# Depthwise convolution of two of four attention steps: from matmuls to ScalarE and GpSimd

**Profile.** The page is one execution under the profiler, slowest core; times in us unless marked ns, Lnnn a source line. Parts: engine busy times, 40 slices in busy tenths (PEclk is TensorE's granted clock), DMA queues, the critical chain, the costliest instruction groups (busy, mean ns, idle before and its releaser), DMA issues.

```text
span 201.2 us, 4876 instructions
## 1 busy us (share of the span) xinstructions
PE 179.4 (89%) x1603; PEld 142.4 (71%) x1604; DVE 128.7 (64%) x479; ACT 107.2 (53%) x261; POOL 89.8 (45%) x129
## 2 busy tenths in 40 slices
PE   7999997999999989998999999977777999999900
PEld 3774444999999985665776885634356999999900
DVE  0967984453363286887999889988767777333300
ACT  2564872555565765422433586483735677666500
POOL 6084037777770683750000001776160577555550
PEclk9987999999999999999999999999799999999985
DMA  6999906467776533227999910111472322310000
GB/s 164 352 401 372 365 12 253 156 198 241 248 176 249 175 73 91 55 54 279 385 376 376 379 54 0 54 56 57 187 225 62 99 80 74 95 27 19 17 21 0
DMA packets 22428, 32.99 MB, mean 164 GB/s; under 512 B 2666, under 2 KB 13038, under 8 KB 22404
## 3 DMA queue, kind: packets, MB, share of 16 engines
q1 hardware_dynamic: 16224, 25.77, 36.3%
q0 software_dynamic: 2496, 4.70, 9.3%
q10 hardware_dynamic: 3684, 2.21, 3.9%
HBM read 11.38 MB, written 14.41 MB: 128 GB/s over the span
## 4 chain that ended last, share of the span: by engine, by line
PE 65%; DVE 15%; DMA 5%; issue 4%; SPq 3%; ACT 3%; POOL 1%; POOLq 1%; DVEq 0%
PE bank L1213 19%; PE bank L1200 5%; PE bank L1141 5%; PE bank L1202 5%; PE bank L1201 5%; PE bank L1151 3%; DMA ring<-table 2%; PE bank L1188 2%; PE bank L1283 2%; PE bank L1284 2%; PE bank L1285 2%; DVE inrow L771 2%; PE bank L1171 2%; PE bank L1354 2%; PE bank L1146 2%
## 5 line engine op out<-in xcount | busy, mean ns | idle before, releaser
L1213 PE MATMUL bank<-ring,act 128*128 128x128 f32 x304 | 42.1, 282 | 0.0
L1213 PEld LDWEIGHTS bank<-ring,act 128*128 128x128 f32 x304 | 36.9, 192 | 0.0
L429 POOL DMA_INDIRECT rows<-pay,pos x16 | 15.6, 973 | 45.0 <-DVE pos L796 41.0
L435 POOL DMA_INDIRECT out<-ybuf,ringX x23 | 24.2, 1050 | 20.5 <-DVE ybuf L898 14.9
L480 ACT ACTIVATE act<-bank 128x512 f32<-128x512 f32 x46 | 27.5, 598 | 9.8 <-PE bank L1202 8.3
L402 POOL DMA_INDIRECT ringX<-rows,idx x23 | 23.2, 1010 | 17.6 <-DVE idx L780 10.9
L882 DVE TENSOR_TENSOR xl<-bank,xh 128x128 f16<-128x128 f32 x46 | 13.2, 288 | 26.5 <-ACT xh L474 25.1
L1200 PE MATMUL bank<-xh,ring 128*128 128x128 f16 x152 | 27.4, 219 | 0.8 <-DVE ring L892 0.3
L1202 PE MATMUL bank<-xh,ring 128*128 128x128 f16 x152 | 27.4, 219 | 0.0
L1201 PE MATMUL bank<-xl,ring 128*128 128x128 f16 x152 | 27.4, 219 | 0.0
L474 ACT CAST xh<-bank 128x128 f16<-128x128 f32 x46 | 12.2, 265 | 24.7 <-PE bank L1188 24.7
(11 more groups left out here) (233 smaller groups left out, 413.0 us busy)
## 6 DMA issues: line engine op xcount, KB each, us to landing
rows<-padrow SPq DMA_DIRECT2D x4, 2128.0 KB, 16.2
ring<-table SPq DMA_DIRECT2D x14, 512.0 KB, 3.2
w1f<-w_in SPq DMA_DIRECT2D x4, 512.0 KB, 7.8
table<-w_in SPq DMA_DIRECT2D x4, 512.0 KB, 11.0
ringX<-rows SPq DMA_DIRECT2D x23, 66.5 KB, 1.9
sorted_y<-ybuf ACTq DMA_DIRECT2D x7, 192.0 KB, 3.3
x<-x_in SPq DMA_DIRECT2D x4, 256.0 KB, 5.3
rows<-xn SPq DMA_DIRECT2D x4, 256.0 KB, 5.4
```

The lines of the kernel that those rows point to most:

```text
L429: nc.gpsimd.indirect_dma_start(out=rows1, out_offset=bass.IndirectOffsetOnAxis(ap=pos1[:, t:t + 1], axis=0), in_=pay[:, t, :], in_offset=N ...
L435: nc.gpsimd.indirect_dma_start(out=out, out_offset=bass.IndirectOffsetOnAxis(ap=ringX[:, n % RX, IDX:IDX + 1].bitcast(U32), axis=0), in_=y ...
L1213: last = nc.tensor.matmul(o, act[:, n % RING, c * P:(c + 1) * P], weights_of(n)[1][:, c * P:(c + 1) * P], start=False, stop=(c == HC - 1))
```

**Timings so far.**

| | us |
|---|---|
| median of 3 runs (lowest, highest) | 202.19 (201.63, 203.62) |
| the profiled execution | 203.02 |
| its span | 201.2 |
| TensorE busy over the span | 179.4 (89%) |
| VectorE busy | 128.7 (64%) |
| ScalarE busy | 107.2 (53%) |
| GpSimd busy | 89.8 (45%) |
| one ScalarE pass over a bank of 128 x 512 (`vrow`, L549) | 0.60 |

**Task.**

```python
def lepe_conv(v, w, b):                # five taps, one filter per channel, padding 2
    x = v.transpose(0, 2, 3, 1).reshape(Bb, H * DV, Ss)
    y = conv(x, w, feature_group_count=H * DV) + b[None, :, None]
...
q, k, v = h @ Wq.T, h @ Wk.T, h @ Wv.T     # h = layernorm(x)
o = mala_attn(q, k, v) + lepe_conv(v, lepe_w, lepe_b)
x = x + (o * (h @ Wg.T)) @ Wo.T

# mala_attn: q, k rotated, then
num = (q @ (k.T v)) * scale + sum(v)
den = (q @ sum(k)) * scale + S
return num / den
...
# feed-forward: top-1 of 8 experts
x = x + 0.5 * (gelu(h @ W1[e] + b1[e]) @ W2[e] + b2[e]) * top_prob
```

**Change tried.** For the second and third steps (a = 1, 2) the values are formed once, across the sequence, in the `mix` bank (three matmuls instead of fifteen). ScalarE scales that bank by each tap's weight per channel: the middle tap into `cv`, the four side taps, shifted, into slices of `side`, which lie in memory that held first-layer weights. GpSimd adds the four slices to `cv`, one after the other, and ScalarE writes the sum back into the bank, where the numerators then accumulate. Steps 0 and 3 keep the old form. The second half of the query projection becomes `turned_queries`, issued after the reciprocals' transposes in steps 1 and 2. The tap weights are loaded beside the bias.

```diff
+        cv = sb("cv", [P, 2, SEQ])
+        side = w1f[:, EXPERTS // 2:, :].rearrange("p k (b s) -> p k b s", b=2)
+        SIDES = [k for k in range(TAPS) if k != TAPS // 2]
...
+            def convolve(a):
+
+                for i in range(len(SIDES)):
+                    pool.wait_ge(tap_ready, TAPS * (a - 1) + i + 2)
+                    if i:
+                        pool.wait_ge(conv_step, len(SIDES) * (a - 1) + i)
+                    nc.gpsimd.tensor_tensor(cv[:], cv[:], side[:, i, :, :], ALU.add).then_inc(conv_step, 1)
+
+            pool.wait_ge(w1_low, EXPERTS)
+            for i, k in enumerate(SIDES):
+                d = k - TAPS // 2
+                last = nc.gpsimd.memset(side[:, i, :, slice(0, -d) if d < 0 else slice(SEQ - d, SEQ)], 0.0)
+            last.then_inc(pool_step, 1)
+            pool.wait_ge(pool_step, 2)
+            for a in (1, 2):
+                convolve(a)
...
+            def across_mix(a):
+
+                return bank[4 + 3 * (a % 2)][:].rearrange("p (b s) -> p b s", b=2)
+
+            def middle_tap(a):
+
+                sc.wait_ge(vt_ready, a)
+                if a > 1:
+                    sc.wait_ge(conv_copied, a - 1)
+                nc.scalar.activation(cv[:], across_mix(a), ACT.Identity, scale=lepe_b[:, 1 + TAPS // 2:2 + TAPS // 2]).then_inc(tap_ready, 1)
+
+            def side_taps(a, *sides):
+
+                for i in sides:
+                    d = SIDES[i] - TAPS // 2
+                    own, shifted = (slice(-d, SEQ), slice(0, SEQ + d)) if d < 0 else (slice(0, SEQ - d), slice(d, SEQ))
+                    nc.scalar.activation(side[:, i, :, own], across_mix(a)[:, :, shifted], ACT.Identity,
+                                         scale=lepe_b[:, 1 + SIDES[i]:2 + SIDES[i]]).then_inc(tap_ready, 1)
+
+            def taps_into_mix(a):
+
+                sc.wait_ge(conv_step, len(SIDES) * a)
+                nc.scalar.activation(across_mix(a), cv[:], ACT.Copy).then_inc(conv_copied, 1)
...
             means(1)
+            middle_tap(1)
+            side_taps(1, 0, 1, 2, 3)
             for a in range(2):
                 if a:
                     spread(a)
                     deviations(U_ATT + a + 2)
+                    taps_into_mix(1)
+                    middle_tap(2)
+                    side_taps(2, 0)
                     values(a + 1)
                 else:
                     values(a + 1)
                     spread(a)
                     deviations(U_ATT + a + 2)
                 normalize_attention(a + 2)
+                if a:
+                    side_taps(2, 1, 2, 3)
                 norm_attention(a + 2)
                 gates(a + 1)
                 if a == 0:
                     means(2)
             spread(2)
+            taps_into_mix(2)
             raw_copy(4, 0, 5)
...
             def queries(a):
                 pe.wait_ge(means_copied, a + 1)
+                columns_of(bank[0], wah[:, 0, :], wal[:, 0, :], a)
+
+            def turned_queries(a):
                 if a:
                     pe.wait_ge(gate_copied, a)
-                columns_of(bank[0], wah[:, 0, :], wal[:, 0, :], a)
                 columns_of(bank[1], wah[:, 1, :], wal[:, 1, :], a).then_inc(q_ready, 1)
...
             def conv(a, *taps_now):
 
-                if a > 1:
-                    pe.wait_ge(gated_ready, a - 1)
+                if a == 3:
+                    pe.wait_ge(gated_ready, 2)
                 for k in taps_now:
                     columns_of(mix(a), cwh[:, k, :], cwl[:, k, :], a, k - TAPS // 2, start=(k == 0), stop=False)
+
+            def values_across(a):
+
+                if a == 2:
+                    pe.wait_ge(gated_ready, 1)
+                columns_of(mix(a), wah[:, 2, :], wal[:, 2, :], a).then_inc(vt_ready, 1)
...
             def numerators(a):
                 pe.wait_ge(qn_ready, a + 1)
+                if a in (1, 2):
+                    pe.wait_ge(conv_copied, a)
...
+            turned_queries(0)
             norm_attention(1)
             conv(0, 0, 1)
             keys_values(0)
@@ -1435,32 +1498,31 @@
             means(1)
             gates(0)
             keys(1)
+            values_across(1)
             conv(0, 3, 4)
             denominators(0)
             for a in range(3):
                 queries(a + 1)
                 if a < 2:
                     values_by_rows(a + 1)
-                    conv(a + 1, 0)
                     turn_reciprocals(a)
-                    conv(a + 1, 1, 2)
+                    turned_queries(a + 1)
                     numerators(a)
                     keys_values(a + 1)
-                    if a == 1:
-                        norm_attention(3)
-                    conv(a + 1, 3)
-                    if a == 0:
-                        norm_attention(2)
+                    norm_attention(a + 2)
                     gates(a + 1)
                     output(a)
                     denominators(a + 1)
                     if a == 1:
                         raw_of_step(0)
                     means(a + 2)
-                    conv(a + 1, 4)
                     keys(a + 2)
+                    if a == 0:
+                        values_across(2)
                     if a == 1:
                         raw_of_step(1)
+                else:
+                    turned_queries(3)
```

More of the change, by code:

```diff
@@ L127, in program @@
         wattn = sb("wattn", [P, 6, P])
-        lepe_b, taps, convw = sb("lepe_b", [P, 1]), sb("taps", [P, TAPS, P]), sb("convw", [P, TAPS, P])
+        lepe_b, convw = sb("lepe_b", [P, 1 + TAPS]), sb("convw", [P, TAPS, P])
         w1f = sb("w1f", [P, EXPERTS, HIDDEN])
@@ L244, in program @@
         q_used, k_used, convw_ready = sem("q_used"), sem("k_used"), sem("convw_ready")
+        vt_ready, tap_ready, conv_step, conv_copied = sem("vt_ready"), sem("tap_ready"), sem("conv_step"), sem("conv_copied")
         qr_ready, kr_ready, gate_copied, vrow_copied, means_copied = (
@@ L328, in _ @@
             sp.dma_start(lepe_b[:], lepe_in).then_inc(attn_loaded, 16)
-            sp.dma_start(taps[:], taps_in.to_broadcast([P, TAPS, P])).then_inc(attn_loaded, 16)
+            sp.dma_start(convw[:], taps_in.to_broadcast([P, TAPS, P])).then_inc(attn_loaded, 16)
             sp.wait_ge(tables_ready, 1)
@@ L405, in _ @@
             pool.wait_ge(attn_loaded, 64)
-            nc.gpsimd.tensor_tensor(convw[:], taps[:], wattn[:, 2, None, :].to_broadcast([P, TAPS, P]), ALU.mult).then_inc(convw_ready, 1)
+            nc.gpsimd.tensor_tensor(convw[:], convw[:], wattn[:, 2, None, :].to_broadcast([P, TAPS, P]), ALU.mult).then_inc(convw_ready, 1)
             def sort_back(t, tiles):
@@ L540, in attention_weights @@
                 sc.wait_ge(convw_ready, 1)
-                nc.scalar.activation(lepe64[:], lepe_b[:], ACT.Copy, scale=WSCALE)
+                nc.scalar.activation(lepe64[:], lepe_b[:, 0:1], ACT.Copy, scale=WSCALE)
                 nc.scalar.activation(cwh[:], convw[:], ACT.Copy, scale=WSCALE).then_inc(wah_ready, 1)
@@ L1513 @@
     wattn = np.stack([q, q[:, swap], turned("L0_attn_Wv"), turned("L0_attn_Wg"), k, turned("L0_attn_Wo")], axis=1)
+    lepe = np.ascontiguousarray(np.concatenate([arr("L0_attn_lepe_b").reshape(D, 1), arr("L0_attn_lepe_w").reshape(D, TAPS)], axis=1))
     taps = np.ascontiguousarray(arr("L0_attn_lepe_w").reshape(D, TAPS).T).reshape(1, TAPS, D)
@@ L1523 @@
         "w1_in": w1, "bias_in": bias, "w2_in": w2,
-        "wattn_in": np.ascontiguousarray(wattn), "lepe_in": arr("L0_attn_lepe_b").reshape(D, 1), "taps_in": taps,
+        "wattn_in": np.ascontiguousarray(wattn), "lepe_in": lepe, "taps_in": taps,
         "cf_in": cf, "ch_in": ch, "sel_in": sel,
```

**After the run.** The changed kernel takes 206.4 us (median of 4 runs, 206.03 to 206.64), the kernel before in the same comparison 202.03 us. The ratio is 1.02 with a 95% interval of 1.0142 to 1.0257: 4.4 us slower, outside the forecast range. The profiled execution took 206.03 us, its span is 204.0 us against 201.2 us before.

What follows compares the result with a forecast made beforehand. VectorE was taken to set the pace in attention; gains of about 0.9 us and a loss of some 0.4 us made about -0.5 us, less an unsized VectorE loss beside GpSimd: 202.0 us, range 200.0 to 204.6.

Steps and rivals of the forecast that it cites:

- 24 matmuls fewer would bring almost nothing: Attention steps: TensorE gives up about 5.2 us of convolution matmuls, little of it on the path.
- the last term of the sum: Attention steps: whatever VectorE loses while GpSimd streams beside it, to be taken off the gain; no size given.
- the rest of the sum: Gains of about 0.9 us and a loss of some 0.4 us, together about -0.5 us.
- the 1.2 worked out: GpSimd: one addition takes about 1.2 us, going by its 1.54 us for 640 elements; five us per step.
- Finished well before the numerators: GpSimd's four additions per step, about five us, are done well before the numerators need the sum.
- The gains: One tap fewer before the second step's output projection and another before the first routing logits: together about 0.9 us.
- The wait of 0.36 us for the output projection: Second step: one tap (0.65 us) fewer before the output projection can return VectorE's 0.36 us wait.
- The wait of 0.63 us before the first routing logits: Before the first routing logits: one tap fewer can return most of this 0.63 us wait.
- called only near the path: ScalarE: of twelve added passes of about 0.6 us, only the last, before the raw copy, stands near the path.
- The loss at the front: Second step: its values (three matmuls, 0.65 us) stand ahead of the first denominators; some 0.4 us shows.
- The rival for a slower kernel: Attention: without filler TensorE idles and its clock falls, giving 205 us; slower by over 1% had chance 0.22.
- The estimate of 3 us for such a fall inside attention: Attention: a fall of TensorE's clock stretches the matmuls between VectorE's steps by some 3 us.

**Why the prediction was wrong.**

The main cause: the GpSimd additions hold up VectorE's instructions, and VectorE set the pace. With the additions cut from 512 to 8 columns and all else left as changed, the kernel took 202.73 us, the time of before (202.56 us beside it), instead of 206.4 us; with eight full additions, whose result nobody used, put beside the old kernel, it took 210.23 us.

- That VectorE and not TensorE sets the pace in the attention steps was right, and so was the conclusion that 24 matmuls fewer would bring almost nothing. With the additions cut, and so with 24 matmuls fewer and no hold-up, the ratio to before was 0.9975 (0.9932 to 1.0017).
- The step that failed is the last term of the sum, "less whatever VectorE loses while GpSimd streams beside it". It was named and given no size: the rest of the sum is -0.5 us, which leads to 201.7 us, so the forecast of 202.0 had at most 0.3 us for it. A GpSimd addition takes 1.26 us, close to the 1.2 worked out, but a VectorE instruction with two SBUF inputs, or one of the normalization's `tensor_scalar`s, that began inside one ended only after it: the residual took 2.05 us instead of 1.04, the normalization 1.57 instead of 0.60, the addition of the rotated queries 1.62 instead of 0.69. The first happened to fall where VectorE would have waited 0.98 us for TensorE before; the other two lie between the reciprocals of the second and the third step, a stretch that grew from 11.87 to 13.56 us. "Finished well before the numerators" was true (the last sum was ready 3.4 us before ScalarE took it), but it asked only when the sum is ready, and not what the additions do to the engine everybody waits for.
- The Trainium skill, page SBUF — State Buffer, section Who interferes with whom, says that a VectorE instruction with two SBUF inputs, or in a two-port mode (it counts `tensor_scalar` among the candidates), and a GpSimd instruction that reads SBUF exclude each other for a whole instruction, while one with at most one SBUF input outside those modes is not touched. The trace agrees: two-input additions and the normalization were held (1.62 and 1.57 us), the scaled queries that read PSUM (0.68 us) and the statistics (0.87 us for four) were not.
- The gains were half right. The wait of 0.36 us for the output projection, before the attention's residual, was gone, though VectorE also came later; with the additions cut it was 0.27 us in an execution with a low clock there, and gone with TensorE's waits filled as well. The wait of 0.63 us before the first routing logits grew to 0.85: ScalarE's pass that writes the sum into PSUM (0.59 us), called only near the path, stands directly ahead of the copy for which TensorE then waited (0.68 us).
- The loss at the front, put at 0.4 us, was there: VectorE waited 0.66 us for the first denominators, behind the newly formed values.
- The rival for a slower kernel was the wrong one in the main. TensorE's clock did fall, from 2.4 to 1.2 GHz, around the end of a wait of 2.98 us for VectorE, at 108.8 us: 0.50 from 109 to 110 us, 0.76 on average from 106 to 113. But filling its waits with idle matmuls, which brought the clock there to 1.00, left the kernel at 205.34 us, and cutting the additions as well brought it to 202.44 us. The clock over the whole span does not explain the difference either: at the same mean granted clock of 0.977, two executions of the changed kernel took 206.20 and 206.64 us and two of the kernel before 202.46 and 202.19 us. The estimate of 3 us for such a fall inside attention was too high: in the traces it cost 0.33 us between the reciprocals of two steps while VectorE was held up by GpSimd (13.56 against 13.23 with the waits filled), and 0.85 us (12.88 against 12.03) when it was not, the latter read from an execution 5 us longer than its median.

What the two traces account for: from the rotation of the second step's keys (88.52 us before, 88.05 after) to the first routing logits (119.47 and 121.47) the changed kernel loses 2.47 us; from there to the end 0.80 us, with a granted clock of 0.60 instead of 0.76 at the start of the second feed-forward layer; ahead of both it was 0.47 us earlier. That makes the 2.8 us between the spans. The medians lie 4.4 us apart: the profiled execution of before, 203.02 us, was 1 us longer than its median, that of the changed kernel 0.4 us shorter, and 0.2 us lie outside the spans. So 1.6 us of the 4.4 come from executions other than the two traced, and no trace shows where they arise. The loss at the second feed-forward layer goes with the clock: with TensorE's waits filled and the additions whole, the profiled execution had a granted clock of 1.00 there and took 81.05 us from the first logits to the end, where the changed kernel took 82.53 and the kernel before 81.73. Whether the delay in attention brings that lower clock about stays open; all of the loss vanished in the median when the additions were cut.

**What to carry to other kernels.**

Before work goes to GpSimd, ask which VectorE instructions will run beside it and whether VectorE sets the pace there: here each addition of 1.26 us on GpSimd that met a VectorE instruction with two SBUF inputs, or the normalization's `tensor_scalar`, cost it about 1 us. Look for the sign of it in the timeline, the same VectorE instruction with the same operands and another duration, and put such GpSimd work where VectorE reads PSUM or is idle. Matmuls taken from an engine that is waiting brought nothing here, and, with VectorE held up, left it idle for 2.98 us at a stretch, around whose end its clock fell.

**What the runs showed of the hardware.**

- The hold-up did not shrink with the VectorE instruction: one of 128 x 4 took 1.25 us instead of 0.16 beside an addition of 1.3 us, one of 128 x 512 took 1.62 instead of 0.69.
- Where eight additions that nobody waited for were put beside the old kernel, back to back in two groups of four, the two engines took turns, one VectorE instruction to one addition: four residuals in 5.09 us beside four additions in 5.30 us. They cost the old kernel 7.7 us (210.23 against 202.56), nearly twice what the whole change cost: all four residuals, the shift and both normalization blocks met an addition each, while in the changed kernel the residuals took 2.05 us and the shift went free. How many instructions are hit depends on where the additions happen to begin; what decides it was not tried.
